# Chunk 1 of a state-space kernel loaded as one tile and three, chunk 0's convolution behind the first alone, and three pairs of expert loads issued later

**Profile.** How to read it: one execution, slowest core, us unless ns; L and a number is a source line. 1 busy time by engine, 2 the same in 40 slices (tenths; PEclk the granted TensorE clock), 3 DMA queues, 4 the chain that set the end, 5 groups by cost and what they waited for, 6 DMA issues and landing times.

```text
span 270.1 us, 2964 instructions; the slowest of 8 cores (262.4 to 270.1 us)
## 1 busy us (share of the span) xinstructions
PE 184.0 (68%) x924; PEld 125.9 (47%) x924; DVE 200.2 (74%) x345; ACT 145.0 (54%) x218; POOL 123.5 (46%) x75
## 2 busy tenths in 40 slices
PE   0088655804593677899979503794855788999993
PEld 0062225300541663367778502683843666366563
DVE  3555565797988899688977649999999875444763
ACT  3286676449437619889999705536152012254451
POOL 2060418463379385978997067896174000000000
PEclk9999985866689797999999955579595797799999
DMA  5859981237733781322368737431410000000002
GB/s 134 261 71 141 184 158 43 77 56 64 76 78 49 191 166 65 138 77 78 91 47 69 81 79 75 77 76 47 75 42 0 0 2 0 0 0 4 0 0 78
DMA packets 10207, 19.92 MB, mean 74 GB/s; under 512 B 1232, under 2 KB 3792, under 8 KB 10064
## 3 DMA queue, kind: packets, MB, share of 16 engines
q1 hardware_dynamic: 9040, 16.59, 32.3%
q0 software_dynamic: 1152, 3.15, 7.6%
HBM read 22.09 MB, written 0.79 MB: 85 GB/s over the span
## 4 chain that ended last, share of the span: by engine, by line
PE 32%; DVE 22%; DMA 19%; issue 11%; POOL 8%; ACT 6%; SPq 0%; DVEq 0%; POOLq 0%; ACTq 0%
DMA Bb<-bc_rows 14%; POOL ring L572 5%; PE banks L1205 5%; DVE xin L1016 5%; PE banks L1171 4%; PE banks L1427 4%; PE banks L1419 4%; PE banks L1283 3%; DMA xin<-x 3%; PE banks L1224 3%; DMA bc_rows<-bcT 3%; DVE ring L1002 3%; DVE u_own L863 2%; POOL ring L569 2%; PE banks L1382 2%
## 5 line engine op out<-in xcount | busy, mean ns | idle before, releaser
L1283 PE MATMUL banks<-diag,uT 128*128 128x128 f32 x352 | 49.6, 307 | 6.7 <-DVE uT L911 3.0
L1283 PEld LDWEIGHTS banks<-diag,uT 128*128 128x128 f32 x352 | 47.8, 220 | 11.0 <-issue 10.9
L1005 DVE SCALAR_TENSOR_TENSOR ring<-banks,ring 128x1024 f32<-128x1024 f32 x32 | 37.9, 1220 | 8.2 <-PE banks L1283 3.8
L569 POOL TENSOR_TENSOR ring<-u,Bb 128x1024 f32<-128x1024 f32 x14 | 33.7, 2429 | 11.4 <-DVE ring L1005 7.0
L572 POOL TENSOR_TENSOR ring<-u_own,Bb 128x1024 f32<-128x1024 f32 x11 | 25.8, 2356 | 22.9 <-DMA Bb<-bc_rows 17.6
L1016 DVE TENSOR_TENSOR_SCAN xin<-banks,h_first,ring 128x512 f32<-128x512 f32 x26 | 31.6, 1264 | 6.0 <-POOL ring L572 5.5
L759 ACT ACTIVATE banks<-delta_own,negA 128x512 f32<-128x512 f32 x26 | 16.9, 682 | 34.2 <-DVE xin L1016 34.2
L572 POOL TENSOR_TENSOR ring<-u,Bb 128x1024 f32<-128x1024 f32 x10 | 24.7, 2474 | 19.7 <-DMA Bb<-bc_rows 10.3
L1002 DVE SCALAR_TENSOR_TENSOR ring<-banks,ring 128x512 f32<-128x512 f32 x32 | 20.5, 681 | 6.9 <-POOL ring L572 6.9
L1309 PE MATMUL banks<-ident,xn 128*128 128x128 f32 x128 | 22.7, 342 | 3.6 <-DVE xn L1029 1.8
L759 ACT ACTIVATE banks<-R,negA 128x512 f32<-128x512 f32 x26 | 16.7, 679 | 13.4 <-DVE ring L1002 10.4
(11 more groups left out here) (163 smaller groups left out, 342.8 us busy)
## 6 DMA issues: line engine op xcount, KB each, us to landing
Bb<-bc_rows SPq DMA_DIRECT2D x26, 256.0 KB, 4.8
Bb<-bc_rows SPq DMA_DIRECT2D x8, 512.0 KB, 4.1
xin<-x SPq DMA_DIRECT2D x4, 512.0 KB, 8.6
wuT<-w_up POOLq DMA_DIRECT2D x4, 384.0 KB, 13.7
wdT<-w_down POOLq DMA_DIRECT2D x4, 384.0 KB, 15.4
xpT<-w_tail SPq DMA_DIRECT2D x1, 1032.0 KB, 8.8
Cb<-bc_rows SPq DMA_DIRECT2D x4, 256.0 KB, 11.4
out<-u SPq DMA_DIRECT2D x2, 256.0 KB, 2.9
```

The lines of the kernel that those rows point to most:

```text
L569: g.tensor_tensor(sum_in_sbuf(q), u[:, h, a:b], row, ALU.mult).then_inc(input_pool, 1)
L1005: last = v.scalar_tensor_tensor(out=drop, in0=keep, scalar=1.0, in1=drop, op0=ALU.mult, op1=ALU.mult, accum_out=acc[:, 1, h, n:n + 1])
L1283: last = t.matmul(sum_in_psum(q)[:, col:col + P], uT[:, a // P + k, i * P:(i + 1) * P], diag[:, d % DIAGS, k * P:(k + 1) * P], start=True, ...
```

**Old kernel.**

| what | value |
|---|---|
| time, median of 3 runs | 275.7 us (274.97 to 276.36) |
| profiled execution, span of the slowest core (core 7) | 270.1 us |
| spans of the 8 cores | 262.4 to 270.1 us |
| DVE (VectorE) busy | 200.2 us, 74% |
| PE (TensorE) busy | 184.0 us, 68% |
| ACT (ScalarE) busy | 145.0 us, 54% |
| POOL (GpSimd) busy | 123.5 us, 46% |
| mean granted TensorE clock, core 7 | 0.848 |
| the software DMA queue (expert loads) | 3.15 MB, 7.6% of 16 engines' span |

**Computes.**

```python
_d['L0_attn_x'] = jax.random.normal(..., (2, 2048, 256))   # D = 256, STATE = 16, CONV = 4

# attention part, on _layernorm(x), in rows of 512 tokens: the state crosses a whole sequence
xc = silu(causal depthwise conv over 4 tokens of x + conv_b)
delta = softplus(xc @ Wd.T + bd);  Bm = xc @ Wb.T;  Cm = xc @ Wc.T
h = exp(A * dt) * h + dt * x_t * B_t          # per channel and state, A = -exp(log_a)
y = sum over states of h * C_t
gate = sigmoid(x @ Wg.T + bg)
x = x + (y * gate) @ Wo.T + bo

# feed-forward part, on _layernorm(x): 8 experts of 352, the best 2 of a token, and a shared one
x = x + moe(_layernorm(x))
```

**Modification.** x is now loaded in five batches: chunk 0, the first tile of chunk 1, its three other tiles, chunk 2, chunk 3. Statistics, deviation and shift are made by batch. The first tile of chunk 1 (the head) is turned by itself into bank 6 and copied by VectorE; chunk 0's convolution waits for chunk 0 and the head. The lists of `STEPS` are reordered: chunk 0's shift and normalisation come right behind its statistics, VectorE normalises half of chunk 0 and copies B's and C's rows of chunk 0, the convolutions of chunks 1 and 2 on VectorE and the silu of chunk 1 come later, chunk 2's copy moves behind one unit's exponential. GpSimd issues only the first pair of expert loads early, and the others ahead of units 20, 25 and 30, which are far units. A table for exponential and logarithm is loaded where needed instead of by a step of the list.

The dispatch of the new steps, the unchanged context and the calls of `load_exp_and_log` in `gate_exp`, `gate_sigmoid` and `decay` are cut.

```diff
@@ -44,13 +44,15 @@
 DIAG_AHEAD = 2
 C_AHEAD, SUM_LAG, WEIGH_LAG, POOL_LAG = 0, 3, 1, 3
 POOL_U = (0, 1, 2, 3)
+BATCHES = ((0, 0, 4), (1, 0, 1), (1, 1, 4), (2, 0, 4), (3, 0, 4))
+HEAD = 1
 PE_CONV = ((0, 1), (1, 1), (3, 0), (3, 1))
 
 
 STEPS = {
     "pe": {
-        0: [("turn", 0, 0), ("bias", 0, 0), ("turn", 1, 0), ("turn", 2, 0), ("conv", 0, 1), ("br", 0, 0), ("z", 0, 0),
-            ("bt", 0, 0), ("z", 0, 1)],
+        0: [("turn", 0, 0), ("head", 1, 0), ("bias", 0, 0), ("conv", 0, 1), ("turn", 1, 0), ("br", 0, 0), ("z", 0, 0),
+            ("z", 0, 1), ("bt", 0, 0), ("turn", 2, 0)],
         3: [("conv", 1, 1), ("ut", 0, 0)],
         6: [("z", 1, 0), ("z", 1, 1)],
         8: [("br", 1, 0), ("ut", 1, 0)],
@@ -67,15 +69,16 @@
         44: [("ut", 3, 0)],
     },
     "act": {
-        0: [("std", 0, 0), ("std", 1, 0), ("norm", 0, 0), ("norm", 0, 1), ("std", 2, 0), ("turn", 0, 0),
-            ("norm", 2, 0), ("turn", 1, 0), ("norm", 2, 1), ("turn", 2, 0), ("bias", 0, 0), ("silu", 0, 0),
-            ("silu", 0, 1), ("br", 0, 0), ("silu", 1, 0), ("exp", 0, 0), ("soft", 0, 0), ("soft", 0, 1), ("bt", 0, 0)],
-        2: [("silu", 1, 1), ("silu", 2, 0)],
-        6: [("silu", 2, 1), ("exp", 2, 0), ("soft", 1, 0), ("soft", 1, 1)],
+        0: [("std", 0, 0), ("norm", 0, 0), ("std", 1, 0), ("turn", 0, 0), ("std", 2, 0), ("turn", 1, 0), ("silu", 0, 0),
+            ("silu", 0, 1), ("bias", 0, 0), ("std", 3, 0), ("soft", 0, 0), ("norm", 2, 0),
+            ("soft", 0, 1), ("bt", 0, 0), ("norm", 2, 1)],
+        1: [("turn", 2, 0)],
+        2: [("silu", 1, 0), ("silu", 1, 1), ("silu", 2, 0)],
+        6: [("silu", 2, 1), ("soft", 1, 0), ("soft", 1, 1)],
         11: [("ut", 1, 0)],
         13: [("soft", 2, 0), ("soft", 2, 1)],
-        16: [("std", 3, 0), ("norm", 3, 1)],
-        23: [("silu", 3, 0), ("silu", 3, 1), ("exp", 3, 0), ("gate", 3, 0)],
+        16: [("std", 4, 0), ("norm", 3, 1)],
+        23: [("silu", 3, 0), ("silu", 3, 1), ("gate", 3, 0)],
         28: [("gate", 3, 1), ("soft", 3, 0)],
         31: [("soft", 3, 1)],
         36: [("part", 3, 0)],
@@ -85,19 +88,20 @@
         48: [("part", 3, 2)],
     },
     "dve": {
-        0: [("stats", 0, 0), ("stats", 1, 0), ("bias", 0, 0), ("shift", 0, 0), ("stats", 2, 0), ("shift", 1, 0),
-            ("norm", 1, 0), ("shift", 2, 0), ("norm", 1, 1), ("conv", 0, 0), ("conv", 1, 0), ("delta", 0, 0),
-            ("R", 0, 0), ("delta", 0, 1), ("R", 0, 1), ("conv", 2, 0)],
+        0: [("stats", 0, 0), ("shift", 0, 0), ("norm", 0, 1), ("stats", 1, 0), ("bias", 0, 0), ("shift", 1, 0), ("norm", 1, 0),
+            ("head", 1, 0), ("stats", 2, 0), ("conv", 0, 0), ("shift", 2, 0), ("norm", 1, 1), ("br", 0, 0), ("stats", 3, 0),
+            ("delta", 0, 0), ("R", 0, 0), ("shift", 3, 0), ("delta", 0, 1), ("R", 0, 1), ("conv", 1, 0)],
         1: [("ut", 0, 0)],
+        2: [("conv", 2, 0)],
         4: [("conv", 2, 1)],
         6: [("delta", 1, 0), ("delta", 1, 1)],
         8: [("br", 1, 0), ("R", 1, 0)],
         9: [("const", 0, 0), ("bt", 1, 0)],
         11: [("R", 1, 1)],
-        12: [("delta", 2, 0), ("stats", 3, 0), ("delta", 2, 1)],
+        12: [("delta", 2, 0), ("stats", 4, 0), ("delta", 2, 1)],
         13: [("br", 2, 0), ("halo", 3, 0), ("R", 2, 0), ("bt", 2, 0)],
         14: [("ut", 2, 0)],
-        15: [("shift", 3, 0)],
+        15: [("shift", 4, 0)],
         16: [("norm", 3, 0), ("R", 2, 1), ("turn", 3, 0)],
         30: [("delta", 3, 0), ("delta", 3, 1)],
         33: [("br", 3, 0)],
@@ -108,6 +112,9 @@
         10: [("u", 1, 0), ("u", 1, 1)],
         15: [("u", 2, 0)],
         17: [("u", 2, 1)],
+        20: [("experts", 0, 1)],
+        25: [("experts", 0, 2)],
+        30: [("experts", 0, 3)],
         33: [("u", 3, 0)],
         34: [("u", 3, 1)],
         36: [("rest", 3, 0)],
@@ -286,12 +293,13 @@
         exp_a, neg_a = sem("exp_a"), sem("neg_a")
         N_CONST = 9
         sel_c_made = sem("sel_c_made")
-        x_loaded = [sem(f"x_loaded{c}") for c in range(NCH)]
-        stats = Count(sem("stats"), 2 * KT)
+        x_loaded = [sem(f"x_loaded{g}") for g in range(len(BATCHES))]
+        stats = sem("stats")
         rstd_made = Count(sem("rstd_made"), 2)
         shift_made = Count(sem("shift_made"))
         normed = [[sem(f"normed{c}_half{j}") for j in range(2)] for c in range(NCH)]
         xn_turned = Count(sem("xn_turned"))
+        head_turned, head_copied = sem("head_turned"), sem("head_copied")
         xn_copied, bt_copied, br_copied, ut_copied = ([sem(f"{s}{c}") for c in range(NCH)]
                                                       for s in ("xn_copied", "bt_copied", "br_copied", "ut_copied"))
         halo_made = sem("halo_made")
@@ -407,7 +415,7 @@
 
         def place(step, c, h):
 
-            early = {("turn", 1): (2, 4), ("turn", 2): (6, 8), ("bias", 0): (4, 5), ("conv", 0): (4 + h, 5 + h), ("bt", 0): (2, 3), ("br", 0): (3, 4)}
+            early = {("head", 1): (6, 7), ("turn", 1): (2, 4), ("turn", 2): (6, 8), ("bias", 0): (4, 5), ("conv", 0): (4 + h, 5 + h), ("bt", 0): (2, 3), ("br", 0): (3, 4)}
             if (step, c) in early:
                 a, b = early[step, c]
             elif step in ("turn", "ut"):
@@ -417,6 +425,7 @@
                 b = a + 1
             return a, b
 
+        head_rows = banks[:, 6, 0:DH * P].rearrange("p (h t) -> p h t", h=DH)
         bias_rows = banks[0:DH * 2 * N, 4, 0:P].bitcast(BF16).rearrange("p (i d) -> p i d", d=P)
 
         def result(step, c, h):
...
@@ -439,6 +448,21 @@
                 if before:
                     pe.wait_ge(*read(*before[-1]))
 
+        def stats_after(g, k=None):
+
+            done = sum(b - a for c, a, b in BATCHES[:g])
+            return 2 * done + (2 * (BATCHES[g][2] - BATCHES[g][1]) if k is None else k)
+
+        def tiles_in(c, j):
+
+            if c == HEAD:
+                return (range(1), 1) if j == 0 else (range(1, KT), 2)
+            return range(2 * j, 2 * j + 2), (0, None, 3, 4)[c]
+
+        def normed_tile(c, k):
+            j = 0 if k in tiles_in(c, 0)[0] else 1
+            return normed[c][j], tiles_in(c, j)[0].index(k) + 1
+
         def token_parts(n):
 
             return (slice(0, CH),) if n < N - 1 else (slice(0, CH // 2), slice(CH // 2, CH))
@@ -454,8 +478,9 @@
 
         @block.sync
         def _(sp):
-            def load_x(c):
-                sp.dma_start(xin[:, c], x[c * CH:(c + 1) * CH, :].rearrange("(k p) d -> p k d", p=P)).then_inc(x_loaded[c], 16)
+            def load_x(g):
+                c, a, b = BATCHES[g]
+                sp.dma_start(xin[:, c, a:b], x[c * CH + a * P:c * CH + b * P, :].rearrange("(k p) d -> p k d", p=P)).then_inc(x_loaded[g], 16)
 
             def store_bc(c):
 
@@ -477,11 +502,12 @@
                 sp.dma_start(Cb[:, i], bc_dram[N + n:N + n + 1, PRE:].partition_broadcast(P)).then_inc(c_loaded[i], 16)
 
             load_x(0)
+            load_x(1)
             sp.dma_start(small_s[:], small).then_inc(small_loaded, 16)
-            load_x(1)
+            load_x(2)
             sp.dma_start(wf[:], w_front).then_inc(front_loaded, 16)
-            load_x(2)
             load_x(3)
+            load_x(4)
             sp.dma_start(WgT[:], w_gate).then_inc(gate_loaded, 16)
             stored = 0
             for g, (part, n) in enumerate(row_groups):
@@ -581,9 +607,8 @@
                 g.tensor_tensor(pb[:, n % P_RING], hb[:, n % H_RING], Cb[:, i].unsqueeze(1).broadcast_to([P, DH, CH]),
                                 ALU.mult).then_inc(weighted_p, 1)
 
-            pool.wait_ge(x_loaded[NCH - 1], 16)
-            for i in range(E // 2):
-                load_experts(i)
+            pool.wait_ge(x_loaded[-1], 16)
+            load_experts(0)
             made = 0
             for q, (part, n, h) in enumerate(units):
                 for step, c, i in STEPS["pool"].get(q, ()):
@@ -591,6 +616,8 @@
                         make_u(c, i)
                     if step == "rest":
                         split_c(i)
+                    if step == "experts":
+                        load_experts(i)
                 while made < len(pool_groups) and first_unit(pool_groups[made]) <= q + DIAG_AHEAD:
                     make_diag(pool_groups[made])
                     made += 1
@@ -607,31 +634,44 @@
         def _(act):
             s = nc.scalar
 
+            holds_exp_and_log = [False]
+
             def load_exp_and_log():
+
+                if holds_exp_and_log[0]:
+                    return
+                holds_exp_and_log[0] = True
                 s.add_instruction(mybir.InstLoadActFuncSet(act_func_set_id=EXP_LOG_SET, name=nc.get_next_instruction_name(),
                                                            engine=mybir.EngineType.Activation))
 
-            def inverse_std(c):
+            def inverse_std(g):
+                c, a, b = BATCHES[g]
+                load_exp_and_log()
                 act.wait_ge(consts_made, 1)
-                act.wait_ge(stats.sem, stats.after(c))
```

(74 more changed lines are left out.)

**Predicted.** The first 42 us were taken as latency-bound, the loop waiting for chunk 0's preparation. 275.7 - 10 + 3 = 268.7, or 268.5 us with part of the near rows' traffic gone; range 263 to 273.5 us.

**Outcome.** Slower: a run takes 4.4% more time than it did.

The change makes the kernel slower: 288.1 us, median of 4 runs (286.2 to 291.1), against 276.0 us for the kernel before (274.97 to 276.95). The ratio is 1.0435, 95% interval 1.0383 to 1.0486, which is 12.0 us.

The account below looks back on a forecast made before the run.

Parts of the forecast that it names:

- Chunk 0's silu comes 5 us earlier: Preparation, first 42 us: chunk 0's normalisation no longer waits for chunk 1, about 5 us; 5 us counted at silu.
- The store and the first broadcast get 5 us faster with the expert loads away: Store of B's rows and first broadcast: 12.9 us before, about 8 with a quiet queue, 5 us more gained.
- The first units run 10 us earlier: Start of the units' loop: earlier silu and faster store and broadcast together bring the first units about 10 us forward.
- The moved convolution and copies cost 3 us: VectorE, before or among the units: chunk 1's convolution, formerly in idle time, and part of chunk 2's preparation cost 3 us.
- The head start passes through the loop, and the tail only moves: Far stage, VectorE busy 39.5 of 45 us: head start passes through, late expert issues cost nothing; tail untouched, only moves.
- The named way to the other side: Loop: late expert loads delay far broadcasts, near units stay paced by row loads; 3 us added, about 278 us; slower: 0.06.

**Why the prediction was wrong.**

The forecast was 268.5 us; the kernel took 288.1. The main cause of the slowdown is the new order of the preparation: chunk 2 is turned and copied only after chunk 0's sum R, and with it VectorE's convolutions of chunk 1 and of chunk 2 came out of idle time and in front of the first and the third near unit. With chunk 2 put back ahead of chunk 0's silu, and the early normalisation of chunk 0, the split of chunk 1 and the late loads kept, the kernel took 277.4 us against 273.1 for the kernel before beside it: 4.3 us over before, not 12.0. The costliest part of the new order is one crossing of two lists: ScalarE has chunk 2's silu ahead of unit 2's exponential, and VectorE makes what that silu reads just ahead of the same unit. With this silu alone moved to unit 6 the kernel took 278.0 us against 274.2, 3.8 over before (one execution, which the spans of the cores in three more bear out).

- **Chunk 0's silu comes 5 us earlier.** This step failed. On the mean of the cores silu came 0.6 us earlier (20.9 us, before 21.5), though the start of the normalisation moved from 11.3 to 8.5 us. ScalarE's list has the copy of chunk 1 ahead of silu, and chunk 1's turn stands in TensorE's list behind chunk 0's convolution. The forecast named the copy and said that not all of the 5 us would reach silu, yet counted 5 there; what the copy cost was the wait for all that it waits for, on the slowest core to 19.4 us. TensorE's convolution also took 6.16 us there instead of 3.61. Then chunk 2's normalisation stands between the two halves of softplus and waits for a shift that VectorE makes behind the first half of R: on the mean of the cores R was ready at 37.8 us, not 34.5.

- **The store and the first broadcast get 5 us faster with the expert loads away.** The mechanism and its size were right. In the kernel before with the three pairs late and nothing else changed, the first broadcast was issued 2.0 us after the store, instead of 7.1, and GpSimd's first input started at 33.9 us on the mean instead of 39.1. It bought nothing at the first unit (43.2 us, before 41.6), since VectorE's convolution in front of that unit then ran beside GpSimd and took 9.0 us instead of 2.9. The time was 276.7 against 274.2 us, ratio 1.0066 (1.0022 to 1.0111).

- **The first units run 10 us earlier.** This step failed with the wrong sign. The first near unit began 5.2 us later (46.8, before 41.6) and the third 11.6 us later (59.2, before 47.6). On the slowest core GpSimd's first input was ready at 39.5 us and lay there until VectorE had waited for chunk 2's copy (39.9 us) and convolved chunk 1 (44.7 us).

- **The moved convolution and copies cost 3 us.** This term was mis-sized, since it priced the moved work at its own duration and not at the waits around it. In VectorE's own busy time it was not far off: the three two-input steps of chunk 1's first half took 6.1 us on the mean instead of 2.3 beside GpSimd's multiplications, and those of chunk 2's first half 3.0 instead of 2.3, but those of its second half only 2.3 instead of 4.9, 1.8 us more in all. The rest is place: both first halves now stand in front of near units, where before they lay in idle time. And the move made the two lists cross: ScalarE stood 8.5 us at chunk 2's silu, for a convolution that VectorE began only after unit 1, and VectorE then stood 3.3 us for unit 2's exponential. With this silu alone moved, the third near unit came 3.2 us earlier, the first scan 5.4 us, and the time was 3.8 us over before instead of 12.0. The forecast had no term for such a wait.

- **The head start passes through the loop, and the tail only moves.** The delay passed through instead: 11.6 us at the third near unit, 10.4 at the first far one, 12.7 when the far units were done. At the first scan the profiled execution was 16.0 us behind, and the whole kernel took 12.0 us longer; these come from different executions, and whether the tail only moved stays open.

- **The named way to the other side,** that the late expert loads hold up the far rows and cost 3 us, is a small part and not the main cause. The late loads alone cost 1.8 us in the old order (0.6 to 3.0). With all loads early again the changed kernel took 283.5 us (two executions) against 274.2, 9.4 over before instead of 12.0. They cost late (in the old order the first scan came 3.0 us later, in the new one 5.5 us) and give a part back early (chunk 1's delta 2.5 us earlier in both).

What stays open is the last 4 us. With chunk 2 first the kernel is 4.3 us over before. The late loads alone cost 1.8 us in the old order, and the split of chunk 1 alone, in the old order with early loads, took 276.5 us (two executions) against 274.2, 2.3 us more; together 4.1 us, which fits, within wide intervals. No run separates what in the split costs.

**What to carry to other kernels.**

When a step is moved so that another may start sooner, read where in every engine's list the step's own inputs are made, and who waits for its result: an engine that runs strictly through its list passes on the latest of all its waits, not the duration of the copy that stands in front. Idle time ahead of a wait is a place where other work can lie at no cost, as VectorE's convolution did here; count what lay in it before removing the wait, and what that work will then run beside. And check pairs of engines for crossings, A's step at unit n waiting for B's step at unit n, since each then delays the other's unit; here the move of one silu, which undid such a crossing, gave back 7 to 8 of the 12 us by the times.

**What was not expected of the hardware.**

VectorE's convolution step with two SBUF inputs took 0.76 us alone and up to 2.73 us beside a GpSimd multiplication of 2.4 us: three of them took 2.33 us in idle time, and mostly 4.3 or 6.3 to 6.5 us beside a row of multiplications. This is why a GpSimd input that came 5.2 us earlier, with the expert loads moved away and nothing else changed, brought no earlier unit. The Trainium skill, in "SBUF — State Buffer", section "SBUF: two separate sides", calls the pair of ports that the two engines share "an exclusive lock, not a bandwidth split", taken for a whole instruction, by a VectorE operation with two SBUF inputs too. The trace agrees: 2.73 us is 0.76 plus about 2 us of a multiplication of 2.4.

TensorE's first convolution ran at half its speed for most of its length, though the granted clock of that stretch (12.5 to 17.6 us, core 6) reads 1.00, the upper of its two levels. The convolution before (core 7) and after, and the weight loads after (start us, us):

```profile
19.58 3.61 PE L1205 MATMUL banks<-xpT,gate 128*128 128x512 f32 x8
12.53 6.16 PE L1262 MATMUL banks<-xpT,gate 128*128 128x512 f32 x8 [0.37 <-DVE xpT L942]
...
16.08 0.34 PEld L1262 LDWEIGHTS banks<-xpT,gate 128*128 128x128 f32 x1 [0.52 <-issue]
16.93 0.34 PEld L1262 LDWEIGHTS banks<-xpT,gate 128*128 128x128 f32 x1 [0.52 <-issue]
17.66 0.19 PEld L1262 LDWEIGHTS banks<-xpT,gate 128*128 128x128 f32 x1 [0.39 <-issue]
18.09 0.15 PEld L1220 LDWEIGHTS banks<-ident,xn 128*128 128x128 f32 x1 [0.24 <-issue]
```

They follow each other by 0.85 us until 16.9, and by 0.43 us after 17.66. In the kernel before, the same convolution began at 19.58 us, after 6.7 us with chunks 0, 1 and 2 turned in them, and its weight loads were 0.43 us apart throughout; after the change it began 3.3 us behind TensorE's first work at 9.2 us. The Trainium skill, in "TensorE: Matmul & The Clock Gate", section "What's actually happening", has an idle array run at 1.2 GHz and a busy one at 2.4; the factor of two in the durations agrees with that, while the granted-clock row does not show it here. Which clock the array really had there is not shown. The early start was partly paid in slower work: the convolution took 2.5 us longer on this core, and 1.8 us longer on the mean of the cores (5.6 us, before 3.8).
